# The expert layers of a chunk interleaved with the next chunk's attention, in a 2048-row layer of linear attention and routed experts

### What does this kernel compute?

```python
# x: 2048 rows of 128, f32
q, k, v = heads(x @ Wq), heads(x @ Wk), heads(x @ Wv)   # 16 heads; feature size 16, 16, 64
A = tril(taylor_exp(q) @ taylor_exp(k).T)               # per head: 1 + s + s*s/2, causal
y = (A @ v) / (row sums of A + 1e-12)
x1 = layernorm(x + y @ Wo)
# routed experts, 12 experts, top 3 by three routers
xa = x1 @ P_w.T
C1, C2, C3 = (combine(softmax(top3(xa @ U.T))) for U in (U1, U2, U3))   # 2048 x 12, zero off the top 3
h = gelu(sum_e C1[:, e:e+1] * (x1 @ W1[e].T))           # W1[e], W2[e]: 128 x 128
out = layernorm(x1 + sum_e C2[:, e:e+1] * (h @ W2[e].T) + C3 @ b2)
```

### Which lines change?

The second stage is taken apart. The experts of chunk c = k - 1 are worked inside the attention of chunk k: the turned x1 and the routers' product come before and after the first half of `attend`, the first layer's banks follow its second half, the second layer's banks come among the next chunk's values. The growth of the state is split: its first bank follows the first half of `attend`, its second comes after the output projection. VectorE no longer adds experts one by one: it multiplies four experts with their weights in one pass, writes the products beside each other, and adds all twelve (thirteen in the second layer) with one reduction that reads with a stride of 128 elements. The softmax's exponentials become powers of e on GpSimd, 128x36 for each chunk, the square root of the last layernorm becomes a power too, and ScalarE uses one table for the whole kernel. The output leaves in 16 transfers in place of 4. The split of the experts' weights (w1 on ScalarE and VectorE, w2 on GpSimd) moves into chunk 0.

```diff
+        LAG = 1
+        FIRST_BANKS = [(C, FB, B)] * (NCH - 2) + [(C, DB, B), (B, C, EB)]
+        SECOND_BANKS = [(DB, C, EB)] * (NCH - 2) + [(C, DB, B), (EB, B, DB)]
+        ORDER = (2, 0, 1)
+        TURN_Y_BANKS = [(A, EB)] * NCH
...
             @block_.sync
...
-                    sp.wait_ge(oc_ready, CPG * (g + 1))
-                    sp.dma_start(out[g * GRP:(g + 1) * GRP, :].rearrange("(c p) d -> p c d", p=P),
-                                 x1_all[:, g * CPG:(g + 1) * CPG, :]).then_inc(out_saved, 16)
-                sp.wait_ge(out_saved, 16 * NGRP)
+                for c in range(NCH):
+                    sp.wait_ge(o_ready, c + 1)
+                    sp.dma_start(out[c * P:(c + 1) * P, :], x1_all[:, c]).then_inc(out_saved, 16)
+                sp.wait_ge(out_saved, 16 * NCH)
...
             @block_.tensor
...
+                def first(c, u):
+                    pe.wait_ge(x1_hi_ready, c + 1)
+                    pe.wait_ge(x1_lo_ready, c + 1)
+                    if c == 0:
+                        pe.wait_ge(w1_lo_ready, NU)
+                    in_parts(FIRST_BANKS[c][u][:], x1_hi, x1_lo, w1_hi, w1_lo, slice(u * EU * D, (u + 1) * EU * D)).then_inc(l1_done, 1)
+                def turn(c):
+                    pe.wait_ge(h_ready, c + 1)
+                    pe.wait_ge(mix_ready, c + 1)
+                    nc.tensor.transpose(FB[:, 2 * P:3 * P], hh[:], ident)
+                    nc.tensor.transpose(FB[0:NE, 3 * P:4 * P], mix_all[:, c, 2, :], ident).then_inc(turned, 1)
+                def second(c, u):
+                    pe.wait_ge(h_lo_ready, c + 1)
+                    if c == 0:
+                        pe.wait_ge(w2_lo_ready, NU)
+                    in_parts(SECOND_BANKS[c][u][:], hT_hi, hT_lo, w2_hi, w2_lo, slice(u * EU * D, (u + 1) * EU * D)).then_inc(l2_done, 1)
...
                 def chunk(k):
-                    n = k + 1
+                    n, c = k + 1, k - LAG
+                    if k:
+                        turn_x1(c)
                     attend(k, 0)
+                    if k:
+                        route(c)
+                    grow_state(k, 0)
                     query_features(n)
-                    grow_state(k, 0)
                     attend(k, 1)
+                    if k:
+                        pe.wait_ge(qf_ready, 2 * n + 2)
+                        first(c, 2)
+                        first(c, 0)
                     turn_y(k, 0)
-                    grow_state(k, 1)
+                    turn_y(k, 1)
                     pe.wait_ge(yt_ready, 2 * k + 1)
+                    if k:
+                        pe.wait_ge(prod1_a, c + 1)
+                        pe.wait_ge(prod1_v, 2 * c + 1)
                     query_rest(n)
-                    turn_y(k, 1)
+                    if k:
+                        first(c, 1)
                     scores(n)
                     project_y(k)
-                    if k:
-                        turn_x1(k - 1)
+                    grow_state(k, 1)
                     if n < LAST:
                         keys(n)
                     for U in range(4, 4 * NGRP):
                         if unit_chunk(U) == k and U != 5:
+                            pe.wait_ge(at_ready, 2 * n + 1)
                             project_unit(U, B)
+                    if k:
+                        pe.wait_ge(prod1_v, 2 * c + 2)
+                        turn(c)
                     grow_delta(k)
-                    if k:
-                        route(k - 1)
                     values(n, 0)
+                    if k:
+                        bias2(c)
+                        pe.wait_ge(x1_ready, k + 1)
+                        second(c, 2)
                     pe.wait_ge(qk_ready, min(k + 4, 4 * NGRP - 2) - (1 if k == 0 else 0))
                     values(n, 1)
+                    if k:
+                        pe.wait_ge(dl_ready, k + 1)
+                        second(c, 0)
+                        pe.wait_ge(v_ready, 2 * n + 1)
+                        second(c, 1)
...
+                f, g = LAST - 1, LAST
+                turn_x1(f)
+                attend(g, 0)
+                route(f)
+                pe.wait_ge(v_ready, 2 * g + 2)
+                first(f, 2)
+                pe.wait_ge(prod2_v, 2 * f)
+                first(f, 0)
+                attend(g, 1)
+                first(f, 1)
+                pe.wait_ge(z_ready, g)
+                turn_y(g, 0)
+                turn_y(g, 1)
+                pe.wait_ge(yt_ready, 2 * g + 2)
...
             @block_.scalar
...
+                def first_products(c):
+                    act.wait_ge(mix_ready, c + 1)
+                    act.wait_ge(l1_done, first_count(c, 2))
+                    if c:
+                        act.wait_ge(hsum_ready, c)
+                    src = FIRST_BANKS[c][2]
+                    for j in range(EU):
+                        last = nc.scalar.activation(prod1[:, 2 * EU + j, :], src[:, j * D:(j + 1) * D], ACT.Copy,
+                                                    scale=mix_all[:, c, 0, 2 * EU + j:2 * EU + j + 1])
+                    last.then_inc(prod1_a, 1)
...
+                def output(c):
+                    act.wait_ge(ors_ready, c + 1)
+                    nc.scalar.activation(x1_all[:, c], x1_all[:, c], ACT.Identity, bias=oshift[:], scale=ors[:]).then_inc(o_ready, 1)
...
                 def chunk(k):
-                    n = k + 1
+                    n, c = k + 1, k - LAG
+                    if k:
+                        take_turned_x1(c)
                     query_squares(n)
                     take_state(k, 0)
+                    if k == 0:
+                        for u in range(NU):
+                            expert_weights_high(u)
+                    if k:
+                        first_products(c)
                     take_turned_y(k, 0)
-                    take_state(k, 1)
+                    take_turned_y(k, 1)
                     rest_squares(n)
-                    take_turned_y(k, 1)
+                    if c >= 1:
+                        output(c - 1)
                     score_squares(n, 0)
                     score_squares(n, 1)
                     if k:
-                        take_turned_x1(k - 1)
+                        gelu(c)
+                    take_state(k, 1)
                     for U in range(4, 4 * NGRP):
                         if unit_chunk(U) == k and U != 5:
                             take_unit(U, B)
+                    if k:
+                        take_hidden(c)
+                    take_values(n, 0)
+                    if k:
+                        second_products(c)
+                    take_values(n, 1)
                     if n < LAST:
                         key_constant(n)
-                    take_values(n, 0)
-                    take_values(n, 1)
...
             @block_.vector
...
+                def routing_sum(c):
+                    dve.wait_ge(picked, c + 1)
+                    step(nc.vector.reduce_sum(wsum[:], ex[:], AX_X))
+                    nc.vector.reciprocal(wr[:], wsum[:]).then_inc(sum_ready, 1)
...
+                def first_mult(c, u):
+                    dve.wait_ge(mix_ready, c + 1)
+                    dve.wait_ge(l1_done, first_count(c, u))
+                    nc.vector.tensor_tensor(prod1[:, EU * u:EU * (u + 1), :], FIRST_BANKS[c][u][:].rearrange("p (e d) -> p e d", d=D),
+                                            mix_all[:, c, 0, EU * u:EU * (u + 1)].unsqueeze(2).broadcast_to([P, EU, D]), ALU.mult)\
+                      .then_inc(prod1_v, 1)
+                def first_sum(c):
+                    dve.wait_ge(prod1_v, 2 * c + 2)
+                    dve.wait_ge(prod1_a, c + 1)
+                    if c:
+                        dve.wait_ge(h_ready, c)
+                    nc.vector.reduce_sum(hsum[:], prod1[:].rearrange("p e d -> p d e"), AX_X).then_inc(hsum_ready, 1)
...
+                def second_mult(c, u):
+                    dve.wait_ge(l2_done, second_count(c, u))
+                    nc.vector.tensor_tensor(prod2[:, EU * u:EU * (u + 1), :], SECOND_BANKS[c][u][:].rearrange("p (e d) -> p e d", d=D),
+                                            mix_all[:, c, 1, EU * u:EU * (u + 1)].unsqueeze(2).broadcast_to([P, EU, D]), ALU.mult)\
+                      .then_inc(prod2_v, 1)
+                def second_sum(c):
+                    dve.wait_ge(prod2_v, 2 * c + 2)
+                    dve.wait_ge(prod2_a, c + 1)
+                    dve.wait_ge(b2_ready, c + 1)
+                    nc.vector.reduce_sum(x1_all[:, c], prod2[:].rearrange("p e d -> p d e"), AX_X).then_inc(y_ready, 1)
+                    dve.wait_ge(y_ready, c + 1)
+                    step(nc.vector.bn_stats(ostats[:], x1_all[:, c]))
+                    if c:
+                        dve.wait_ge(ors_ready, c)
+                    nc.vector.bn_aggr(omv[:], ostats[:]).then_inc(ovar_ready, 1)
                 def chunk(k):
-                    n = k + 1
```

(229 more changed lines are left out.)

279 lines of the change are left out of this document (75 added, 204 removed).

### What does the profiler show before the change?

One profiled execution on the slowest core, in us unless ns is written; L12 is line 12 of the kernel. 1 busy time (PEld: TensorE's weight loads), 2 busy tenths in 40 slices (PEclk: granted clock), 3 DMA queues, 4 the chain that ended last, 5 costly groups with the idle time before them and its releaser, 6 DMA issues.

```text
span 435.7 us, 13181 instructions
## 1 busy us (share of the span) xinstructions
PE 365.7 (84%) x5519; PEld 277.3 (64%) x5519; DVE 246.6 (57%) x844; ACT 212.5 (49%) x462; POOL 167.6 (38%) x244
## 2 busy tenths in 40 slices
PE   5498989898898989898898978886776899999963
PEld 2275767677676757777576767665665666666642
DVE  3345163644536173554626264454265899999996
ACT  2455536363554526454543625341624766666662
POOL 2044061706224260713315050522003577777751
PEclk9779999999999999999999999999899899999986
DMA  7500000002000000000000000000000000000003
GB/s 264 158 3 2 3 2 2 4 2 75 2 4 2 3 2 3 2 3 2 2 3 2 3 4 2 3 2 2 2 3 1 0 2 2 0 2 2 2 1 96
DMA packets 5074, 7.27 MB, mean 17 GB/s; under 512 B 460, under 2 KB 3736, under 8 KB 5016
## 3 DMA queue, kind: packets, MB, share of 16 engines
q1 hardware_dynamic: 5016, 6.44, 4.6%
HBM read 5.39 MB, written 1.05 MB: 15 GB/s over the span
## 4 chain that ended last, share of the span: by engine, by line
PE 58%; DVE 19%; ACT 13%; issue 5%; POOL 3%; DMA 1%; SPq 0%; DVEq 0%; ACTq 0%
DVE at L738 9%; PE ef L325 7%; PE s L351 7%; PE ef L328 7%; PE abcd L285 5%; PE abcd L279 5%; PE ef L337 4%; ACT abcd L549 4%; PE abcd L257 4%; PE abcd L286 4%; PE abcd L287 4%; DVE sx L774 3%; ACT qx L543 2%; POOL rs L990 2%; PE abcd L377 2%
## 5 line engine op out<-in xcount | busy, mean ns | idle before, releaser
L989 POOL TENSOR_TENSOR ve<-mv,cst 128x1 f32<-128x1 f32 x16 | 3.0, 190 | 205.4 <-DVE mv L785 205.4
L738 DVE SCALAR_TENSOR_TENSOR at<-abcd,cst 128x1024 f32<-128x1024 f32 x32 | 37.7, 1220 | 72.5 <-ACT abcd L549 72.5
L325 PE MATMUL ef<-st,qf 128*64 128x66 f32 x960 | 58.4, 223 | 19.6 <-ACT v L554 17.8
L984 POOL TENSOR_TENSOR kf<-k 128x1088 f32<-128x1088 f32 x30 | 66.4, 2236 | 16.2 <-DVE k L750 16.0
L325 PEld LDWEIGHTS ef<-st,qf 128*64 128x64 f32 x960 | 51.9, 138 | 26.3 <-issue 24.3
L328 PE MATMUL ef<-v,at 128*64 128x66 f32 x1024 | 60.9, 224 | 0.0
L536 ACT ACTIVATE qf<-abcd,cst 128x1024 f32<-128x1024 f32 x32 | 33.9, 1110 | 48.9 <-PE abcd L257 48.9
L328 PEld LDWEIGHTS ef<-v,at 128*64 128x64 f32 x1024 | 54.4, 140 | 0.1
L729 DVE TENSOR_SCALAR den<-ef 128x8 f32<-128x8 f32 x32 | 5.3, 166 | 82.0 <-PE ef L337 78.7
L630 ACT ACTIVATE prod<-abcd,mix_all 128x128 f32<-128x128 f32 x128 | 35.8, 357 | 12.1 <-PE abcd L287 11.2
L549 ACT ACTIVATE abcd<-abcd,cst 128x1024 f32<-128x1024 f32 x32 | 33.5, 1084 | 13.5 <-PE abcd L279 13.5
(11 more groups left out here) (132 smaller groups left out, 809.9 us busy)
## 6 DMA issues: line engine op xcount, KB each, us to landing
out<-x_all SPq DMA_DIRECT2D x4, 256.0 KB, 2.3
xT_all<-xT SPq DMA_DIRECT2D x1, 768.0 KB, 7.3
w_raw<-w1T SPq DMA_DIRECT2D x1, 768.0 KB, 4.0
w_raw<-w2T SPq DMA_DIRECT2D x1, 768.0 KB, 4.5
w_raw<-wkv SPq DMA_DIRECT2D x1, 640.0 KB, 5.6
wo_sb<-wo SPq DMA_DIRECT2D x1, 512.0 KB, 8.6
wqk_sb<-wqk SPq DMA_DIRECT2D x1, 256.0 KB, 2.7
xT_all<-xT SPq DMA_DIRECT2D x1, 256.0 KB, 3.1
```

The source lines that it names most:

```text
L325: nc.tensor.matmul(ef[half, p, c:c + VW], qf[k % 2][:, h, half], st[:, h, :], start=first, stop=False, skip_group_check=True)
L738: nc.vector.scalar_tensor_tensor(out=at[:, heads, :], in0=abcd[:, 2 * p:2 * p + 2, :].rearrange("p g (j n) -> p (g j) n", j=4), scalar=1.0 ...
L984: nc.gpsimd.tensor_tensor(out4, here, ahead, ALU.mult).then_inc(kp_ready, 1)
```

### How fast was the old version?

| what | value |
| --- | --- |
| time, median of three runs (lowest to highest) | 439.21 us (439.15 to 439.91) |
| the profiled execution: its own time, its span | 437.49 us, 435.7 us |
| busy: PE, DVE, ACT, POOL | 84%, 57%, 49%, 38% of the span |
| mean granted TensorE clock | 0.969 of full speed |
| first power of the first layernorm on GpSimd (L990) at chunk 0, 14, 15 | 38.6, 315.6, 329.7 us |
| first bank of expert products of chunk 0 | 330.8 us |
| last expert products of the steady part, end of the span | about 424, 435.7 us |
| chain that ended last, by engine | PE 58%, DVE 19%, ACT 13%, issue 5%, POOL 3%, DMA 1% |

### Faster or slower?

The kernel now needs 17.8% more time.

| | kernel before | kernel changed |
| --- | --- | --- |
| median of four runs (lowest to highest) | 439.18 us (437.66 to 439.91) | 517.07 us (516.14 to 518.88) |
| ratio to before, 95% interval | | 1.178 (1.174 to 1.183) |
| span of the profiled execution | 435.7 us | 517.1 us |
| mean granted TensorE clock over the span | 0.969 of full | 0.883 of full |

The change made the kernel 18% slower.

What follows compares the result with a forecast made beforehand. Two stages were taken to bound the kernel, attention and experts; merged, a serial chain per chunk: first layernorm at about 40 us, 14 chunks of 23.8 us, about 46 us of remainder, 419 us span, about 422 us time, range 398 to 455 us.

Steps and rivals of the forecast that it cites:

- Without the expert stage a chunk would take 23.8 us and the time would be 422 us: Attention chunks with experts worked inside: 19.4 us grows to 23.8 us each, giving about 422 us for the kernel.
- The serial chain behind this sum: Attention chunk: 19.4 us plus 0.5, 1.4, 1.4, 1.5 and 0.6 for expert work, less 1.0 for the moved bank.
- The failed step: Routing weights on GpSimd: rows showed the power only at 128x1, 550 ns; the 23.8 us chunk held no term for 128x36.
- the likeliest case: Whole kernel: 14 chunks of 23.8 us, 419 us of span, about 422 us of time; faster by over 0.2% at 0.68.
- the way to the other side: GpSimd's power at 4 us or more delays the second normalization: chunk 26.2 us, time 455 us; slower overall had 0.29.
- The two reductions at 1.6 and 1.8 us: VectorE's sums over experts, 1536 and 1664 elements per chunk, priced from a row of 423 ns for 272.
- TensorE would need 22.6 us in a chunk and VectorE about 18: Engine totals per merged chunk: TensorE 17.4 + 5.2 us; VectorE 9.6 us plus added passes, so VectorE's sum does not bound.
- The interleaving itself does not lose: Working experts inside attention chunks removes the expert stage of about 100 us; faster by over 0.2% was given 0.68.

### Why was the prediction wrong?

**The main cause of the measured outcome is one instruction: GpSimd's power of e over 128x36, 6.16 us, between the router's marks and the routing weights, for which the second normalization waits.** With a subtraction in its place, and all else of the change kept, the kernel took 442.25 us and not 517.07: 74.8 of the 77.9 us. The wait that the trace shows is 3.67 us per chunk; the chunk shrank by 4.9 us (29.2 to 24.3). Nearly all of the rest lies in one place, the stretch from the routing sum to VectorE's pass over the second bank: 4.9 us in most chunks of the changed kernel, where TensorE's granted clock falls to 0.50 to 0.75 of full, and 3.9 us in most chunks without the power, where it stays full. So about 1 us of each chunk is the price of the lower clock. The loss is not the same everywhere: by the two profiled runs it was 6.2 us from chunk 0 to chunk 1, 4.9 us in each of the next 11, and 17.2 us (120.7 against 103.5) from the layernorm of chunk 12 to the end, which holds four powers. Another 3.3 us lie before the first layernorm, where no power of e has run yet and the two kernels have the same code; the power does not explain those.

Point by point:

- *Without the expert stage a chunk would take 23.8 us and the time would be 422 us.* The serial chain behind this sum held no term for the power, and none for the two sums over experts, which stood only in VectorE's total. With the power replaced and the sums read without a stride, the nearest kernel to the one that was summed, a chunk took 23.3 us and the kernel 420.88 us. How near this comes is in part luck. Fourteen chunks took 328.3 us where 333 were forecast, the rest behind them 49.3 us where 46 were, and the first layernorm came 1.7 us late, so errors cancelled; and what held the chunk was TensorE's own work (97.6% busy), not the chain whose terms were added up. No run tests those terms one by one.
- *The failed step: the power over 128x36 was left out of the likeliest case*, since the only row, 128x1 at 550 ns, did not say what a column costs. It was named as the way to the other side, "if it costs 4 us or more", at 455 us and within the range. That way the mechanism was right, but 26.2 us for the chunk was too little. The power costs 0.55 us for 1 column, 3.25 us for 18 and 6.16 us for 36: 0.16 us for each more. It is worth 74.8 us with the strided sums (517.07 against 442.25 us) and 91.3 us without the stride (512.14 against 420.88 us), so of the 95 us between forecast and result it carries most in either order. With the power over 18 columns the kernel took 458.13 us, but with the slow sums in it, so that run does not confirm the 455 us; a power of 6.16 us, and TensorE's lower clock behind it, were in none of the cases considered.
- *The two reductions at 1.6 and 1.8 us, from 423 ns for 272 elements.* They took 2.79 and 3.09 us: they step 512 bytes from one element to the next. With adjacent elements the same counts took 1.75 and 1.87 us. The row that was used reads 17 neighbouring elements at a time, so it is a row of another access. In proportion to its 272 elements it gives 2.4 and 2.6 us; the 1.6 and 1.8 us hold only if part of the 423 ns is fixed, which the prediction does not say. The stride was worth 21.4 us once the power was out of the way (442.25 to 420.88 us), but only 4.9 us under it (517.07 to 512.14 us).
- *TensorE would need 22.6 us in a chunk and VectorE about 18.* In the kernel without power and stride TensorE was busy 97.6% of 23.3 us, 22.8 us, with its clock full in the steady part, and VectorE 72.6%, 17.0 us. Right.
- *The interleaving itself does not lose.* Right: with both prices taken away the kernel gained 4% on the one before (ratio 0.958), and with the power away but the strided sums kept it gained nothing (ratio 1.006).

Neither GpSimd's total nor its sharing of anything with VectorE was the trouble. The same power, put back where nothing waits for it, left the kernel at 442.87 us. And the exponential on ScalarE, with a table load of 1.28 us before it in each chunk and another before the gelu, took 461.58 us: two table loads in every chunk were cheaper than the power that replaced them, though still dearer than the kernel before (ratio 1.052).

The Trainium skill, "SBUF — State Buffer", section "Door 1: The DMA port swizzle", states that consecutive accesses to one 16-byte line of SBUF run at full bandwidth and that each access to a new line pays. This case agrees for VectorE: with 512 bytes between elements a reduction of 1536 took 2.79 us, with 4 bytes 1.75 us. No run tries a stride in between, so the length of the line is not shown here.

The Trainium skill, "ScalarE: Activation LUTs", section "What ACT_TABLE_LOAD costs", gives 1283 ns for a load and 1380 ns for a drain. The load agrees (1.28 us); the timeline here shows the exponential starting 0.02 us behind it, and the load itself right behind the activation before, so no drain stands in this case's path, and the measurement decides.

### What carries over to other kernels?

An operation that moves to another engine needs a price at its own size and kind before anything else is summed. Where a row shows it at one element per partition only, the price per element is the open question, and the likeliest case should not set it to zero. A slow instruction hurts by its place: ask what waits for its result, and what else that waiter has to do in the meantime. And a saving under a longer wait shows little until that wait is gone: the sums were worth 4.9 us before the power was taken out and 21.4 us after, so a small result of one edit alone does not clear it.

### What did the hardware show that was not expected?

- GpSimd's power: 0.55 us for 128x1, 3.25 us for 128x18, 6.16 us for 128x36, 0.16 us for each further column; a subtraction of the same 128x36 takes 0.26 us, ScalarE's exponential of it 0.23 us.
- VectorE's reduction: 2.79 us for 128x1536 with 512 bytes between elements, 1.75 us with adjacent ones (3.09 and 1.87 us for 1664): about 1.6 times.
- TensorE fell to its lower clock behind an idle time of 3.65 us (from 235.4 to 239.0 us): 0.69 and 0.75 of full over the next 6 us in the chunk shown, and 0.50 over 3 us in others. With the power over 18 columns it was idle for 0.95 us at the same place and its clock stayed at 1.00.
